# Branch sums one row tile ahead, two turned sums between mix products, and expert weights ahead of expert slots

## What was changed

VectorE adds the branches of row tile u + 1 before it takes the statistics of row tile u. TensorE issues the turns of sums 0 and 1 between the mix products of row tiles 2 and 3, and the gate products follow with the turns of sums 2 to 4 two tiles ahead; the three filler products that stood there (`keep_warm(1, 2)`) are gone. The one-hot table of the first expert tile is made in two pieces (row tiles 0 and 1, then 2 to 4). VectorE cuts the weights before it reads the slot numbers instead of behind them. On TensorE two of the five steps of a product for the second tile move behind the slot product, `turn_h(0)` moves up, and the weight product stands ahead of the second tile's up product.

```diff
--- before.py
+++ after.py
@@ -1039,9 +1039,11 @@
                 nc.vector.tensor_tensor(acc[:, t, :], acc[:, t, :], ps[0:R, MIX[t], 0:C],
                                         ALU.add).then_inc(mix_added, 1)
 
+            add_branches(0)
             for u in range(NT + 1):
+                if u + 1 < NT:
+                    add_branches(u + 1)
                 if u < NT:
-                    add_branches(u)
                     dve.wait_ge(mix_added, u + 1)
                     nc.vector.bn_stats(stats[0:R, u, :], acc[:, u, :]).then_inc(ln_stats, 1)
                 if u >= 1:
@@ -1090,10 +1092,10 @@
             then(nc.vector.scalar_tensor_tensor(first_key[:, :, :],
                                                 ps[0:R, 5, 0:NT * NX].rearrange("p (t e) -> p e t", e=NX)[:, 0:TURNED, :], 1.0,
                                                 sel[:, :, 0:TURNED].rearrange("p t e -> p e t"), ALU.add, ALU.mult))
-            for g in range(TURNED):
-                nc.vector.tensor_tensor(oh_first[:, g, :, :],
-                                        cst_sb[0:R, CST_DST + 1:CST_DST + 129].unsqueeze(1).to_broadcast([R, NT, 128]),
-                                        first_key[:, g, :].unsqueeze(2).to_broadcast([R, NT, 128]),
+            for g, t0, t1 in ((0, 0, 2), (0, 2, NT), (1, 0, NT)):
+                nc.vector.tensor_tensor(oh_first[:, g, t0:t1, :],
+                                        cst_sb[0:R, CST_DST + 1:CST_DST + 129].unsqueeze(1).to_broadcast([R, t1 - t0, 128]),
+                                        first_key[:, g, t0:t1].unsqueeze(2).to_broadcast([R, t1 - t0, 128]),
                                         ALU.is_equal).then_inc(first_slots, 1)
 
             step = mark(nc.vector.tensor_tensor(more_gt[:, :, :],
@@ -1148,25 +1150,6 @@
                                     cst_sb[0:R, CST_ROW:CST_ROW + 2 * NT].unsqueeze(2).to_broadcast([R, 2 * NT, XTILES]),
                                     ALU.mult).then_inc(place_ready, 1)
 
-            dve.wait_ge(slots_ps, 1)
-            then(nc.vector.tensor_scalar(token_2[:, :], ps[:, 3, 0:XTILES], -1.0, 0.0, ALU.add, ALU.max))
-            nc.vector.tensor_scalar(token_i[:, :], token_2[:, :], 1, None, ALU.logical_shift_right).then_inc(tokens_ready, 1)
-            then(nc.vector.scalar_tensor_tensor(empty[:, :], ps[:, 3, 0:XTILES], 0.0,
-                                                cst_sb[:, CST_EMPTY:CST_EMPTY + XTILES], ALU.is_equal, ALU.mult))
-            nc.vector.tensor_tensor(dest_i[:, :], token_i[:, :], empty[:, :], ALU.add).then_inc(dest_ready, 1)
-
-
-            then(nc.vector.scalar_tensor_tensor(end_e[:, :], base_e[:, :], float(NX), more_e[:, :], ALU.add, ALU.add))
-            then(nc.vector.tensor_tensor(past[:, :, :],
-                                         cst_sb[0:R, CST_G:CST_G + XTILES].unsqueeze(2).to_broadcast([R, XTILES, NX]),
-                                         end_e[:, :].unsqueeze(1).to_broadcast([R, XTILES, NX]), ALU.is_ge))
-            nc.vector.scalar_tensor_tensor(own_expert[:, :], iota[0:R, 0:XTILES], float(NX), iota[0:R, 0:XTILES],
-                                           ALU.is_lt, ALU.mult)
-            then(nc.vector.tensor_reduce(meta[:, 0:XTILES], past[:, :, :], AX.X, ALU.add))
-            nc.vector.tensor_tensor(meta[:, 0:XTILES], meta[:, 0:XTILES], own_expert[:, :], ALU.add)
-            then(nc.vector.tensor_copy(meta[:, XTILES:XTILES + 1], end_e[:, NX - 1:NX]))
-            nc.vector.tensor_copy(meta_i[:, :], meta[:, :]).then_inc(meta_ready, 1)
-
             dve.wait_ge(exp_ready, 1)
             then(nc.vector.tensor_reduce(den[:, :], prob[:, :, :], AX.X, ALU.add))
             then(nc.vector.reciprocal(den[:, :], den[:, :]))
@@ -1182,6 +1165,25 @@
                 last = nc.vector.tensor_tensor(wt_tile[:, s], oh_tile[:, :, :],
                                                wcut[:, s, :].unsqueeze(2).to_broadcast([R, 2 * NT, XTILES]), ALU.mult)
             last.then_inc(weights_cut, 1)
+            dve.wait_ge(slots_ps, 1)
+            then(nc.vector.tensor_scalar(token_2[:, :], ps[:, 3, 0:XTILES], -1.0, 0.0, ALU.add, ALU.max))
+            nc.vector.tensor_scalar(token_i[:, :], token_2[:, :], 1, None, ALU.logical_shift_right).then_inc(tokens_ready, 1)
+            then(nc.vector.scalar_tensor_tensor(empty[:, :], ps[:, 3, 0:XTILES], 0.0,
+                                                cst_sb[:, CST_EMPTY:CST_EMPTY + XTILES], ALU.is_equal, ALU.mult))
+            nc.vector.tensor_tensor(dest_i[:, :], token_i[:, :], empty[:, :], ALU.add).then_inc(dest_ready, 1)
+
+
+            then(nc.vector.scalar_tensor_tensor(end_e[:, :], base_e[:, :], float(NX), more_e[:, :], ALU.add, ALU.add))
+            then(nc.vector.tensor_tensor(past[:, :, :],
+                                         cst_sb[0:R, CST_G:CST_G + XTILES].unsqueeze(2).to_broadcast([R, XTILES, NX]),
+                                         end_e[:, :].unsqueeze(1).to_broadcast([R, XTILES, NX]), ALU.is_ge))
+            nc.vector.scalar_tensor_tensor(own_expert[:, :], iota[0:R, 0:XTILES], float(NX), iota[0:R, 0:XTILES],
+                                           ALU.is_lt, ALU.mult)
+            then(nc.vector.tensor_reduce(meta[:, 0:XTILES], past[:, :, :], AX.X, ALU.add))
+            nc.vector.tensor_tensor(meta[:, 0:XTILES], meta[:, 0:XTILES], own_expert[:, :], ALU.add)
+            then(nc.vector.tensor_copy(meta[:, XTILES:XTILES + 1], end_e[:, NX - 1:NX]))
+            nc.vector.tensor_copy(meta_i[:, :], meta[:, :]).then_inc(meta_ready, 1)
+
             dve.wait_ge(weights_ps, 1)
             then(nc.vector.tensor_reduce(slot_w[:, :], ps[:, 5, 0:3 * XTILES].rearrange("p (s g) -> p g s", s=3),
                                          AX.X, ALU.add))
@@ -1473,28 +1475,30 @@
             mix_attention(4)
             pe.wait_ge(bn_left, 4)
             pe.wait_ge(bn_right, 4)
-            for t in range(2, NT):
+            mix_gin(2)
+
+            def turn_sum(u):
+                if u >= 2:
+                    pe.wait_ge(x2T_ready, u - 1)
+                pe.wait_ge(mix_added, u + 1)
+                for m in range(KC):
+                    last = nc.tensor.transpose(ps[:, u % 2, m * R:(m + 1) * R],
+                                               acc[:, u, m * 128:(m + 1) * 128], ident[0:R, 0:R])
+                last.then_inc(x2T_ps, 1)
+
+            turn_sum(0)
+            turn_sum(1)
+            for t in range(3, NT):
                 mix_gin(t)
 
-
-
             pe.wait_ge(gate_centred, 1)
-            for u in range(NT + 1):
-                if u < NT:
-                    if u >= 2:
-                        keep_warm(1, 2)
-                        pe.wait_ge(x2T_ready, u - 1)
-                    pe.wait_ge(mix_added, u + 1)
-                    for m in range(KC):
-                        last = nc.tensor.transpose(ps[:, u % 2, m * R:(m + 1) * R],
-                                                   acc[:, u, m * 128:(m + 1) * 128], ident[0:R, 0:R])
-                    last.then_inc(x2T_ps, 1)
-                if u >= 1:
-                    t = u - 1
-                    pe.wait_ge(x2T_ready, t + 1)
-                    for k in range(KC):
-                        last = nc.tensor.matmul(ps[0:R, 5, t * NX:(t + 1) * NX], x2T[:, k, t * R:(t + 1) * R],
-                                                gate_c[:, k, :], start=(k == 0), stop=(k == KC - 1))
+            for t in range(NT):
+                pe.wait_ge(x2T_ready, t + 1)
+                for k in range(KC):
+                    last = nc.tensor.matmul(ps[0:R, 5, t * NX:(t + 1) * NX], x2T[:, k, t * R:(t + 1) * R],
+                                            gate_c[:, k, :], start=(k == 0), stop=(k == KC - 1))
+                if t + 2 < NT:
+                    turn_sum(t + 2)
             last.then_inc(gate_ps, 1)
             keep_warm(16, 2)
 
@@ -1538,10 +1542,11 @@
                                             start=(m == 0), stop=(m == MC - 1))
                 last.then_inc(down_ps, 1)
 
-            def first_tile(g, k, bank):
-                for t in range(NT):
+            def first_tile(g, k, bank, t0, t1):
+                for t in range(t0, t1):
                     last = nc.tensor.matmul(ps[:, bank, k * 128:(k + 1) * 128], x2n[0:R, t, k * 128:(k + 1) * 128],
-                                            oh_first[:, g, t, :], start=(t == 0), stop=(t == NT - 1))
+                                            oh_first[:, g, t, :], start=(t == 0), stop=(t == NT - 1),
+                                            skip_group_check=True)
                 return last
 
             def first_up(g, rows, bank):
@@ -1555,10 +1560,12 @@
             keep_warm(9, 6)
             pe.wait_ge(first_slots, 1)
             pe.wait_ge(x2n_ready, NT)
-            first_tile(0, 0, 2)
-            first_tile(0, 1, 2).then_inc(x_turned, 1)
+            first_tile(0, 0, 2, 0, 2)
             pe.wait_ge(first_slots, 2)
-            first_tile(1, 0, 4)
```

(24 more changed lines are left out.)

## What the kernel has to compute

```python
xn = _layernorm(x, axis=-1)
x = x + gnn(xn, edges, ...) + mix(xn[None], ...)[0]          # 625 x 256
x2 = _layernorm(x, axis=-1)
...
logits = xf @ gate_w + gate_b
probs = jax.nn.softmax(logits, axis=-1)
top2_vals, top2_idx = jax.lax.top_k(probs, 2)
cw = jnp.zeros((N, Ee), dtype=xf.dtype).at[jnp.arange(N)[:, None], top2_idx].add(top2_vals)
def step(acc, params):
    w1, bb1, w2, bb2, we = params
    h = jax.nn.gelu(xf @ w1 + bb1, approximate=False)
    y = h @ w2 + bb2
    return (acc + we[:, None] * y, None)
out = x + scan(step, zeros, (W1, b1, W2, b2, cw.T))
```

## Where the time went without the edit

| what | value |
|---|---|
| time, median of 3 runs | 197.78 us (197.77 to 198.09) |
| time of the profiled execution | 197.91 us |
| its span in the trace | 195.9 us |
| granted TensorE clock, mean | 0.976 |
| busy TensorE (PE) | 174.4 us, 89% |
| busy VectorE (DVE) | 123.8 us, 63% |
| busy ScalarE (ACT) | 84.2 us, 43% |
| busy GpSimd (POOL) | 56.0 us, 29% |
| scatters (line 537) | 14, 22.3 us busy, 26.6 us idle before them, 21.6 of it ended by the landing of the scatter before |

### Its profile

How to read it: one execution, slowest core, us unless ns; L and a number is a source line. 1 busy time by engine, 2 the same in 40 slices (tenths; PEclk the granted TensorE clock), 3 DMA queues, 4 the chain that set the end, 5 groups by cost and what they waited for, 6 DMA issues and landing times.

```text
span 195.9 us, 4074 instructions
## 1 busy us (share of the span) xinstructions
PE 174.4 (89%) x1292; PEld 117.6 (60%) x1293; DVE 123.8 (63%) x374; ACT 84.2 (43%) x193; POOL 56.0 (29%) x74
## 2 busy tenths in 40 slices
PE   3999999999999999899977999989999999998400
PEld 1656647665556557677756868566777667775200
DVE  2779999899999799323857768734544445545100
ACT  3336582868695878300022285432322432223100
POOL 2088840002010000000000000555655555653332
PEclk9999999999999999999999999999999999999955
DMA  4919910000050000299940322133232332233011
GB/s 124 315 25 296 361 42 0 3 2 3 0 217 0 3 0 5 63 347 361 367 150 2 95 82 92 28 107 55 36 54 39 54 54 45 39 57 54 9 19 21
DMA packets 14383, 17.75 MB, mean 91 GB/s; under 512 B 2442, under 2 KB 11199, under 8 KB 14239
## 3 DMA queue, kind: packets, MB, share of 16 engines
q1 hardware_dynamic: 11343, 14.22, 22.1%
q0 software_dynamic: 2736, 3.25, 9.9%
q10 hardware_dynamic: 288, 0.07, 0.2%
HBM read 14.98 MB, written 3.12 MB: 92 GB/s over the span
## 4 chain that ended last, share of the span: by engine, by line
PE 80%; DMA 7%; DVE 6%; issue 3%; ACT 2%; POOL 1%; POOLq 0%; DVEq 0%; ACTq 0%
PE ps L1536 11%; PE ps L1521 10%; PE ps L1310 9%; PE ps L1291 8%; PE ps L1260 7%; PE ps L1325 6%; PE ps L1427 6%; DMA out_dram<-A_space,dest_i 5%; PE ps L1441 4%; PE ps L1367 4%; PE ps L1529 2%; PE ps L1543 2%; PE ps L1361 2%; PE ps L1347 2%; PE ps L1515 1%
## 5 line engine op out<-in xcount | busy, mean ns | idle before, releaser
L584 ACT ACTIVATE arena<-ps,ones_c 125x626 f32<-125x626 f32 x40 | 29.3, 783 | 10.8 <-PE ps L1310 10.8
L537 POOL DMA_INDIRECT out_dram<-A_space,dest_i x14 | 22.3, 1592 | 26.6 <-DMA out_dram<-A_space,dest_i 21.6
L1536 PE MATMUL ps<-arena,hT_uT 128*128 (+1 forms) x112 | 26.7, 381 | 1.5 <-ACT hT_uT L746 1.5
L746 ACT ACTIVATE hT_uT<-ps,cols_sb 128x128 f32<-128x128 f32 x48 | 13.7, 368 | 30.3 <-PE ps L1529 30.3
L1521 PE MATMUL ps<-arena,yT 128*128 (+1 forms) x48 | 22.7, 595 | 0.0
L1536 PEld LDWEIGHTS ps<-arena,hT_uT 128*128 128x128 f32 x112 | 20.2, 190 | 3.9 <-issue 1.7
L521 POOL DMA_INDIRECT gT<-x2n_rows,token_i x1 | 1.3, 1297 | 69.7 <-DVE token_i L1153 69.7
L832 DVE TENSOR_TENSOR arena<-arena,w 128x630 f16<-128x630 f16 (+1 forms) x48 | 20.4, 466 | 0.0
L1310 PE MATMUL ps<-qkT 32*125 32x313 f32 x160 | 18.6, 472 | 0.1
L1291 PEld LDWEIGHTS ps<-arena 128*128 128x128 f16 x324 | 14.1, 98 | 7.4 <-issue 6.4
L1199 DVE COPY hT_uT<-ps 128x512 f32<-128x512 f32 x12 | 8.3, 692 | 13.8 <-PE ps L1521 13.8
(11 more groups left out here) (220 smaller groups left out, 269.5 us busy)
## 6 DMA issues: line engine op xcount, KB each, us to landing
arena<-fw_dram SPq DMA_DIRECT2D x16, 512.0 KB, 7.8
qk_space<-fb_dram SPq DMA_DIRECT2D x1, 1024.0 KB, 4.4
wqkv_sb<-wqkvT_dram SPq DMA_DIRECT2D x2, 384.0 KB, 5.0
out_dram<-acc SPq DMA_DIRECT2D x5, 125.0 KB
x2n_rows<-y SPq DMA_DIRECT2D x5, 125.0 KB
gw_sb<-gw_dram SPq DMA_DIRECT2D x2, 256.0 KB, 4.8
x_sb<-x_dram SPq DMA_DIRECT2D x2, 224.0 KB, 4.0
cst_sb<-cst_dram SPq DMA_DIRECT2D x1, 433.0 KB, 5.3
```

What stands on the lines that cost most here:

```text
L537: nc.gpsimd.indirect_dma_start(out=out[:, :], out_offset=bass.IndirectOffsetOnAxis(ap=dest_i[:, g:g + 1], axis=0), in_=y_all[:, g * C:(g + ...
L584: nc.scalar.activation(P[:, n % SLOTS, :, 0:HALF], ps[0:R, b:b + 2, 0:HALF], ACT.Square, bias=ones_c[0:R, 0:1]).then_inc(squares_ready, 1)
L1536: last = nc.tensor.matmul(ps[:, 3, 0:C], hT_t[:, m, :], arena[:, bass.ds(e * EXPERT + (KC * HID + m * C), C)], start=(m == 0), stop=(m == ...
```

## Timing with the edit

The kernel needs nearly the same time, 0.41% less.

The changed kernel takes 197.14 us (median of 14 runs, 196.12 to 198.7). The kernel before, run beside it, takes 198.11 us (14 runs, 197.65 to 198.78). The ratio is 0.9959, 95% interval 0.994 to 0.9979: faster by 0.4%, 0.97 us by the medians; the interval is worth 0.4 to 1.2 us. The profiled execution took 196.75 us, against 197.91.

What follows compares the result with a forecast made beforehand. GpSimd's chain of scatters was taken to bound the kernel, so only the first scatter's start counted: released by the gathers 1.05 us earlier, 197.78 - 1.05 = 196.7 us; range 195.9 to 197.7 us in 8 of 10 cases.

Steps and rivals of the forecast that it cites:

- The step from 132.12 to 131.05: GpSimd's first scatter: start moves from 132.12 to 131.05, after gathers ending at 130.74 and 0.3 us between issues.
- The scatters and not TensorE set the end: GpSimd's 14 scatters, 4.51 us apart, set the end; expert tiles come about every 4.1 us, so later scatters wait.
- The gathers would release the first scatter: On GpSimd the gathers end at 130.74 and, instead of the first scaled tile, release the first scatter at 131.05.
- the first scaled tile, forecast for 129.3: First expert tile scaled 1.9 us sooner, since the first down product no longer stands behind the weights ending at 127.96.
- Gate stage, 0.9 us: Mix and gate products up to logits: turn, copy and three fillers give about 1.06 us, taken as 0.9 us sooner.
- Slot numbers 0.3 us later: VectorE makes slot numbers behind the weights, at 124.1 against 123.82; gathers start and end 0.3 us later.
- The two-piece table gains next to nothing: First expert tile's one-hot table in two pieces: next to no gain, as fillers keep TensorE until the whole table is there.
- The other side, wider spacing of the scatters: Strongest contrary case: mean scatter spacing 4.66 us, thirteen spacings cost 1.95 us, time 198.7 us; no chance given for it.

Runs made afterwards that it cites:

- the gate stage alone: Kernel before, with only branches added one row tile ahead, two sums turned between mix products, three fillers removed; ratio 0.9953 to the kernel before, median 197.93 us.
- the slots and weights alone: Changed kernel with gate products and branches as before; weights ahead of slot numbers, two-piece table and moved second-tile products kept; ratio 0.9983 to the kernel before, 198.14 us.
- eight fillers: Changed kernel with 8 instead of 16 filler products on TensorE between gate products and rank products; ratio 0.9958 to the kernel before, median 197.96 us.

## Review

### Why the prediction was right

The predicted 196.7 us was 1.05 us below the 197.78 of the kernel before; measured were 0.97 us by the medians (197.14 against 198.11), ratio 0.9959, interval 0.994 to 0.9979, which is 0.4 to 1.2 us. That the two numbers lie so close is in part luck: the interval is ten times wider than their distance, and two terms of the sum erred in opposite directions (below). The step from 132.12 to 131.05 is 1.07 us and was carried as 1.05, which changes nothing.

**Main cause.** The end is set by GpSimd's 14 scatters, each of which waits for the landing of the one before, and the change lets the first of them start 1.32 us earlier (132.12 to 130.80). Nothing behind it changed: 13 spacings took 58.63 us before and 58.73 after, and the last scatter started 1.22 us earlier. That the landings pace the scatters is read from the trace (they end 23.4 of the 25.4 us in which GpSimd idles before them); no run took that wait out. Of the 1.32 us, 0.12 were there before the changed stretch began (where executions differ), 0.71 come from the gate stage (first mix product to logits 7.52 us before, 6.81 after) and 0.49 from the order of weights and slots with the moved products on TensorE (logits to first scatter 18.33 before, 17.84 after). Counted from the logits, the first scaled tile came 0.93 us earlier (17.44 to 16.51), but the last of the five gathers ended 0.89 us later (16.65 to 17.54) and took over as what the scatter waits for; so only 0.49 are left. Before, TensorE idled 0.96 us for the weights ahead of the first down product; after, it did not wait for them. How the 0.49 us divide between the earlier weights and the moved products no run shows. With either half alone its own distance came out the same: 6.81 with the gate stage alone, 17.85 with the slots and weights alone. The times of the halves (ratios 0.9953, interval 0.9928 to 0.9978, and 0.9983, interval 0.9952 to 1.0014) agree with this, but the intervals are too wide to divide the gain.

**The scatters and not TensorE set the end: right.** TensorE is busy 89% of the span and the chain of waits gives it 80%, yet two fillers more in each pass of its loop, which made its last tile 3.1 us later, left the time at 0.9931 of the kernel before (interval 0.9902 to 0.996); had TensorE set the end, it would have been 1.011. The chain of waits passes from the scatters to TensorE where the trace puts a wait down to a tile that was scaled shortly before, though that scatter needed an earlier one (at 171.50, 0.35 us behind the eleventh tile, it is the tenth scatter, which needs the tenth).

**The gathers would release the first scatter: right.** The forecast was 131.05, measured 130.80; the first scaled tile, forecast for 129.3, was ready at 129.47. With one gather more ahead, first gather to first scatter took 7.90 us instead of 6.64 and the ratio was 0.9986 (interval 0.9958 to 1.0015); with one fewer it took 6.21, and the ratio was 0.9906 (interval 0.9877 to 0.9936). With one fewer the scaled tile releases the scatter again, so the gathers held it by only 0.43 us.

**Gate stage, 0.9 us: too large.** It gave 0.71. The sum of the pieces called removed was 1.06, less something for the statistics of the last row. Those cost nothing: they were done at 112.62, and the logits waited until 112.96 for the last gate product. The sum was too large for another reason: it counted a turn of 0.23 us among the pieces removed. That turn is not gone: both first turns, 0.43 us, now stand between the mix products on TensorE, which works in order, and the second of them had cost nothing in the chain before, since it ran while the first was copied. The three later turns took 0.27 to 0.28 us in the chain instead of 0.21 to 0.23. Against that, the first gate product took 0.34 instead of 0.60.

**Slot numbers 0.3 us later: too late.** The first gather started at 124.16, against 124.13. From the end of `row_tile`, the last table ahead of them, to that of `token_i` it took 2.73 us, and the forecast had 3.13 (2.63 + 0.1 + 0.4): the steps on VectorE overlap at their ends (the weights begin 0.09 us before `row_tile` is done, the slot numbers 0.08 before the weights are), and one step of the weights took 0.17 instead of 0.28. Up to the end of `row_tile` the forecast was 0.14 us too early (0.9 earlier than before, measured 0.76), behind it 0.40 us too late. The two errors offset each other in part, and the first scatter came 0.25 us before its forecast.

**The two-piece table gains next to nothing: right.** From `first_key` to the first product with the table it took 1.19 us before and 1.18 after, since nine fillers hold TensorE meanwhile.

**The other side, wider spacing of the scatters: it did not come.** Their mean was 4.52 us, against 4.51 before. In the other profiled executions it lay between 4.49 and 4.59; at 4.59 (slots and weights alone) the 13 spacings took 1.0 us more than before, half of the 1.95 us of that case.

### What to carry to other kernels

A busy share of 89% and a chain of waits that runs through TensorE do not make it the engine that sets the end: compare the pace of the last producer (here 4.10 us a tile) with that of the last consumer (4.52 us a scatter), and test it by adding work to the producer. When a chain of equal links is the slower one, what comes before its first link counts, and the links themselves; a gain ahead of the first is worth having until the next thing that releases the link is reached (here the gathers that stand before the first scatter on the same engine). Reckon the step from "ready" to "issued" among the terms: it was 0.9 us here between a scaled tile and its scatter.

### What the runs showed of the hardware

- A scatter of 128 rows took 3.29 to 3.83 us from its start to its landing in the chain of waits of the kernel after, and until the next one started 0.8 to 0.9 us more went by; together that is the spacing of 4.1 to 4.7 us between these. For 1.56 to 1.66 us of it GpSimd itself was busy. The Trainium skill, page "DMA: Bandwidth & Descriptors", section "Anatomy of one DMA — SWDGE (gpsimd) path", puts a DMA from GpSimd at about 2.0 us fixed plus its bytes at 436 GB/s, most of the fixed part being the wait for the receipt of the write; for 128 KB its formula gives an estimate of 2.3 us. This accumulating scatter by rows took 1.0 to 1.5 us longer than that, and the measurement decides.
- The granted clock can fall in one execution and not in another, behind the same instructions on TensorE. Between 113 and 118 us it was 1.00 in the profile of the changed kernel and 0.67 with the gate stage alone, though TensorE had been busy for 7.86 of the 9 us before in both; 16 fillers took 3.95 us instead of 2.29 and, since TensorE works in order, held the rank product by 1.1 us. Within that stretch the clock stood at 0.50 from 113 to 116 us, the lower of two levels. In neither execution had TensorE stood idle for more than 1.08 us at a time since 95 us. The Trainium skill, page "TensorE: Matmul & The Clock Gate", section "What's actually happening", knows only two levels, 1.2 and 2.4 GHz, and says of the rise at a kernel's start that its moment varies from run to run. The trace agrees on the levels: single microseconds of that stretch stand at 0.50 or 1.00, apart from the two in which the clock changes. What varied here was a fall in the middle of the program.
- Executions of the changed kernel spread by 2.6 us (196.12 to 198.7); with eight fillers, which in the profiled execution were over 1.4 us before the rank product, by 2.3 (196.86 to 199.16). Two stretches differ from one profiled execution to the next: the fillers at the lower clock, which held the rank product by 1.1 us in two of eight, and the 13 spacings of the scatters, which took 58.31 to 59.63 us in all. Which of them makes the long executions was not found.
